# Third layer of a four-layer graph network: who computes the values, the remainders and the third words of the edge messages, in which batches, and how the dot products are summed

## The chip, the cores and the metric

The kernel runs on one core of one Trainium2 chip. The metric is the device time of one execution in microseconds; a version's time is the median of several runs. Beside the timed runs there is one profiled execution, whose trace gives every row shown here.

## The reference, cut to what matters

Four graph layers run one after the other on 6250 nodes of 64 features and 200000 edges, each followed by a residual sum and a layer norm. The change touches the third layer only:

```python
Wh = h @ W + b
sc = softplus(deg_coeff[0] * deg_v + deg_coeff[1])
Wr = Wh[row]; Wc = Wh[col]
dot = sum(Wr * Wc, axis=-1)
sim = dot / maximum(nr * nc, EPS)          # nr, nc: norms of Wr and Wc
base = adj_v * sc * (row != col)
prop_pos = segment_sum((base * relu(sim))[:, None] * Wc, row)
prop_neg = segment_sum((base * -relu(-sim))[:, None] * Wc, row)
coeff = softmax(coeff_param); scale = softplus(scale_param)
return scale * (coeff[0] * prop_pos + coeff[1] * prop_neg + coeff[2] * Wh)
```

## The kernel before, in words

The nodes are padded to 49 blocks of 128. Edges lie sorted into the 49 x 49 pairs of a row block and a column block, with up to 128 edge slots in each pair. A step `n` of the third layer takes 7 pairs (`G`) of one row block `j`; 7 steps (`NQ`) make a block, 343 steps (`NG`) the layer. All engines run loops over `n`, each in its own order written out by hand, and meet by semaphores only. What one step does:

- SyncE loads the index rows of the 7 pairs, spread to all 128 partitions, into a ring `rw` of six (L1142), and the one-hot matrices of the row ends (`OSD`) into a ring `osp` of 16 (L1150).
- `columns` turns the index rows into one-hot matrices: every third step on ScalarE in two passes (Abs L1232, Relu L1234), the others on VectorE in one (`is_equal`, L1284).
- `ends` on TensorE (L1192, L1199) picks, by products with the one-hot matrices, the 65 numbers (64 features and the inverse norm) of each edge's column end and row end. The table `Ws` holds each number as three bf16 words, so there are 3 x 7 matmuls for each end. Two PSUM buffers stand for each end; the next but one step waits until they are read (`c_ev`, `r_used`).
- ScalarE copies the column ends to `Wc` in SBUF (L1242), which has room for two blocks.
- `products` on VectorE multiplies the row ends in PSUM with `Wc` (L1292) and then sums the 64 features of each edge (L1294), step by step. After the seventh step `coefficient(j)` makes the edge weights of the whole block (L1302 to L1312).
- `values` multiplies `Wc` with the weights, in fp32: pairs 0 to 2 of a step on ScalarE (`KA` = 3, L1251), pairs 3 to 6 on GpSimd (L1169). The results go to word 0 of a ring `V3` of four step buffers, each with three fp32 planes. The upper 16 bits of a plane are the bf16 word that TensorE reads (`S3`).
- The remainder, value less its first word, goes to plane 1: pairs 0 to 2 on VectorE (`remainder`, L1316, at the head of VectorE's loop), pairs 3 to 6 on GpSimd (L1174). The third word, remainder less its own upper half, is made by GpSimd for all seven pairs (L1179).
- `spread` on TensorE (L1211) multiplies the three words with the one-hot row ends and sums the 49 pairs of a block in PSUM.
- VectorE adds the three sums into `X` after each block (L1332, L1334; "collect" below). After each seventh block come the layer norm of seven blocks (`normalise`, L852 to L866, with ScalarE's square root L871), the projection for the fourth layer on TensorE (L936, L945), and its attention rows (L877 to L883).

In loop `n` GpSimd handles the values of step n-8, the remainder of n-9 and the third word of n-10; TensorE does `ends` for n+1 and spreads n-11; VectorE collects the block that ended at n-12.

Of the kernel before, what the change touches and what calls it, by code (L numbers as in the profile page):

```python
# [9 lines left out]
BF16 = mybir.dt.bfloat16  # L10
# [43 lines left out]
def gnn_kernel(nc, x, src, dst, eattr, ew, ew2, W1n, b1n, W1r, Wl1, bl1, W2n, b2n, W2r, Wl2, bl2,  # L54
               W2g, b2g, dcoef, cpar, spar, W3, watt, bias3, out):
    with ExitStack() as ctx:
# [1045 lines left out]
        rows_s = part(2 * G * 64 * NR, G * D).rearrange("p (k f) -> p k f", f=D)  # L1102
        pc = [[ps[4 + i][:, 256 + 64 * x_:256 + 64 * x_ + NB] for x_ in range(3)] for i in range(2)]
        pcs = [ps[4 + i][:, 448:512] for i in range(2)]
        v3parts = [EDG[:, 3 * G * D * i:3 * G * D * (i + 1)] for i in range(4)]
        V3 = [v.rearrange("p (s k f) -> p s k f", s=3, f=D) for v in v3parts]
        S3 = [v.bitcast(BF16).rearrange("p (s k f h) -> p s k f h", s=3, f=D, h=2)[:, :, :, :, 1] for v in v3parts]
        o3 = 2 * G * 64 * NR + 2 * G * D
        osp = [part(o3 + 448 * i, 448) for i in range(7)] + [EDG[:, 12 * G * D + 448 * i:12 * G * D + 448 * (i + 1)] for i in range(9)]
# [10 lines left out]
        rem3, low3, rem3p = on(hid, NB), on(relu, NB), on(outp, NB)  # L1120
        p3_t, p3_ev, p3_mm, p3_out = sem("p3_t"), sem("p3_ev"), sem("p3_mm"), sem("p3_out")
        att, t5_st, ax_st = sem("att"), sem("t5_st"), sem("ax_st")
        NLAST = 49 * (NGB - 1) + 63 + 10 + 4 * (GB - 1) + 1
# [5 lines left out]
        def due3(n):  # L1129

            g, s = divmod(n - 63, 49)
# [29 lines left out]
        def pairs3_pool(pool):  # L1161
            for n in range(NLAST):
                m = n - 8
                if 0 <= m < NG:
                    j, i0 = m // NQ, G * (m % NQ)
                    pool.wait_ge(coef.at, j + 1)
                    if m >= 4:
                        pool.wait_ge(spr.at, m - 3)
                    vm_p.by(pool.tensor_tensor(V3[m % 4][:, 0, KA:G, :], Wc[:, j % 2, i0 + KA:i0 + G, 0:D],  # L1169
                                               bc(edge[:, 6 + j % 2, i0 + KA:i0 + G].unsqueeze(2), [P, G - KA, D]), ALU.mult))  # L1170
                m = n - 9
                if 0 <= m < NG:
                    pool.wait_ge(vm_p.at, m + 1)
                    rem3p.by(pool.tensor_tensor(V3[m % 4][:, 1, KA:G, :], V3[m % 4][:, 0, KA:G, :], S3[m % 4][:, 0, KA:G, :], ALU.subtract))  # L1174
                m = n - 10
                if 0 <= m < NG:
                    pool.wait_ge(rem3p.at, rem3p.o + m + 1)
                    pool.wait_ge(rem3.at, rem3.o + m + 1)
                    low3.by(pool.tensor_tensor(V3[m % 4][:, 2, :, :], V3[m % 4][:, 1, :, :], S3[m % 4][:, 1, :, :], ALU.subtract))  # L1179

        def pairs3_pe(pe):
# [21 lines left out]
            def spread(m):  # L1203
                j = m // NQ
                if j >= 2:
                    pe.wait_ge(coll.at, j - 1)
                pe.wait_ge(os_ld[m % 4].at, 16 * (m // 4 + 1))
                pe.wait_ge(low3.at, low3.o + m + 1)
                for k in range(G):
                    i = G * (m % NQ) + k  # L1210
                    ins = pe.matmul(ps[4 + j % 2][:, 0:3 * D], OSn[m % NOS][:, k, :], S3[m % 4][:, :, k, :], start=(i == 0), stop=(i == NB - 1))  # L1211
                spr.by(ins)
# [3 lines left out]
            for n in range(NLAST):  # L1216
                if n + 1 < NG:
                    ends(n + 1)
                if 0 <= n - 11 < NG:
                    spread(n - 11)  # L1220
                b, g, _ = due3(n)
                if b is not None:
                    project_pe(pe, b, W3s, (6, 7), 2 * NGB + b // GB + 1, p3_t, p3_ev, p3_mm, p3_out)
                if g is not None:
                    project_mm(pe, GB * g + GB - 1, W3s, (6, 7), p3_ev, p3_mm, p3_out)

        def pairs3_act(act):
# [8 lines left out]
            def ends(n):  # L1236
                h, j, i0 = n % 2, n // NQ, G * (n % NQ)
                act.wait_ge(c_got.at, n + 1)
                if j >= 2:
                    act.wait_ge(vm_a.at, n - 2 * NQ + 1)  # L1240
                    act.wait_ge(vm_p.at, n - 2 * NQ + 1)
                c_ev.by(act.activation(Wc[:, j % 2, i0:i0 + G, :], ps[h][:, 0:65 * G].rearrange("p (k f) -> p k f", f=65), ACT.Copy))  # L1242

            def values(m):
# [3 lines left out]
                if m >= 4:  # L1248
                    act.wait_ge(spr.at, m - 3)
                for k in range(KA):  # L1250
                    ins = act.activation(V3[m % 4][:, 0, k, :], Wc[:, j % 2, i0 + k, 0:D], ACT.Copy, scale=edge[:, 6 + j % 2, i0 + k:i0 + k + 1])  # L1251
# [9 lines left out]
            for n in range(NLAST):  # L1261
# [6 lines left out]
                if 0 <= n - 12 < NG and (n - 12) % (NQ * GB) == NQ * GB - 1:  # L1268
                    j = (n - 12) // NQ
# [9 lines left out]
        def pairs3_dve(dve):  # L1279
# [6 lines left out]
            def products(n):  # L1286
# [33 lines left out]
            for n in range(NLAST):  # L1320
                if 0 <= n - 9 < NG:
                    remainder(n - 9)
# [6 lines left out]
                if 0 <= n - 12 < NG and (n - 12) % NQ == NQ - 1:  # L1329
                    j = (n - 12) // NQ  # L1330
# [1007 lines left out]
```

## Time and profile before

| what | value |
|---|---|
| median of 3 runs | 3815.82 us (3812.74 to 3816.24) |
| profiled execution, its own time | 3803.94 us |
| span of its trace | 3802.2 us |
| granted TensorE clock, mean | 0.93 of full speed |
| busy: TensorE / VectorE / ScalarE / GpSimd | 79% / 82% / 57% / 36% of the span |
| third layer, first to last multiplication of `products` | 1875.3 to 2819.0 us |

The span is what the trace covers; the profiled execution took 1.7 us more than its span, and lies 11.9 us below the median of the runs. Busy shares are means over the four layers, which have different limits; the third layer is one stage of about 970 us among them.

### The profile page before, as it was taken

Reading aid. Unit: us, or ns where it says so; the run is one execution under the profiler, and the core shown is the slowest. Engines: PE = TensorE matmul, PEld = TensorE weight load, DVE = VectorE, ACT = ScalarE, POOL = GpSimd, SP = SyncE. Lnnn points to the kernel's source line nnn. Section 1 sums busy time; section 2 is a strip of 40 time slices with the busy share of each in tenths; the row PEclk is TensorE's granted clock in tenths of the full one; section 3 lists DMA queues with packets and bytes.
Section 4 is the critical chain, followed back from the end, with each engine's and each line's share of the span. In section 5 each row is a group of like instructions: output and inputs, shape, how many; then the busy total and the mean of one; then the engine's idle time right before and its main releaser. Section 6 shows DMA issues by size and latency. Waiting matters only on the chain.

```text
span 3802.2 us, 124955 instructions
## 1 busy us (share of the span) xinstructions
PE 3011.9 (79%) x50473; PEld 2686.6 (71%) x50473; DVE 3118.7 (82%) x6534; ACT 2164.2 (57%) x5758; POOL 1355.7 (36%) x1644
## 2 busy tenths in 40 slices
PE   0288888888888869999778777787776888888786
PEld 0177777777777759899677777777766777777775
DVE  7599999999999933223599999999977889888996
ACT  5323333333333320000388888888866888888887
POOL 2000000000000000000088887887883555555554
PEclk9999999999999989999899999999986878888887
DMA  8156666666666689898687777777747888888884
GB/s 216 55 157 207 207 208 208 209 210 209 207 210 208 214 284 380 344 339 323 232 269 239 253 250 242 250 256 232 247 157 248 265 260 272 269 270 260 270 270 141
DMA packets 655934, 907.61 MB, mean 239 GB/s; under 512 B 363977, under 2 KB 587882, under 8 KB 636411
## 3 DMA queue, kind: packets, MB, share of 16 engines
q1 hardware_dynamic: 633240, 800.64, 65.5%
q10 hardware_dynamic: 19763, 94.38, 6.5%
q8 instruction: 406, 6.65, 0.7%
q0 software_dynamic: 2352, 4.52, 0.6%
q14 instruction: 173, 1.42, 0.1%
HBM read 651.96 MB, written 247.40 MB: 237 GB/s over the span
## 4 chain that ended last, share of the span: by engine, by line
DVE 37%; PE 31%; DMA 9%; issue 8%; ACT 7%; SPq 2%; POOL 1%; ACTq 0%; DVEq 0%; POOLq 0%
PE ps L630 7%; PE ps L976 7%; DVE U L758 5%; DMA U<-AD 3%; DVE A L1292 3%; DVE EDG L781 3%; DVE EDG L1316 3%; DMA A<-ROWS 3%; DMA T<-ROWS 3%; DVE U L1284 3%; PE ps L1199 2%; DVE U L1666 2%; DVE EDG L1671 2%; ACT U L546 2%; PE ps L1211 2%
## 5 line engine op out<-in xcount | busy, mean ns | idle before, releaser
L546 ACT ACTIVATE U<-ps 128x512 bf16<-128x512 f32 (+1 forms) x637 | 359.1, 573 | 666.0 <-PE ps L642 664.5
L1169 POOL TENSOR_TENSOR EDG<-U,edge 128x256 f32<-128x256 f32 x343 | 244.1, 712 | 780.4 <-DVE edge L1312 678.6
L1491 ACT ACTIVATE U<-U,T 128x65 f32<-128x65 f32 x1806 | 459.7, 340 | 76.4 <-PE ps L1582 65.5
L491 POOL DMA_INDIRECT U<-REC,nod x49 | 45.0, 918 | 1163.5 <-PE ps L586 1042.5
L976 PE MATMUL ps<-U 128*128 128x192 bf16 x4802 | 416.9, 248 | 30.8 <-DMA U<-AD 30.5
L1199 PE MATMUL ps<-U 128*128 128x65 bf16 x7203 | 296.8, 198 | 173.4 <-DVE A L1292 171.5
L976 PEld LDWEIGHTS ps<-U 128*128 128x128 bf16 x4802 | 401.9, 98 | 39.3 <-DMA U<-AD 35.9
L781 DVE TENSOR_TENSOR EDG<-edge,EDG 128x896 bf16<-128x896 bf16 x686 | 407.8, 620 | 10.0 <-DMA OSD<-EDG 9.1
L1199 PEld LDWEIGHTS ps<-U 128*128 128x128 bf16 x7203 | 258.0, 100 | 195.8 <-DVE A L1292 191.0
L1519 POOL TENSOR_TENSOR U<-U 128x455 f32<-128x455 f32 x258 | 275.8, 1069 | 296.2 <-DVE U L1666 296.2
L655 PE MATMUL ps<-EDG,U 128*128 128x193 bf16 x2401 | 312.9, 252 | 62.3 <-ACT U L546 40.8
L630 PE MATMUL ps<-U 128*128 128x98 bf16 (+1 forms) x5292 | 341.8, 224 | 0.3 <-DVE U L758 0.3
L1179 POOL TENSOR_TENSOR EDG<-EDG 128x448 f32<-128x448 f32 x343 | 332.4, 969 | 26.0 <-DVE EDG L1316 26.0
L630 PEld LDWEIGHTS ps<-U 128*128 128x128 bf16 x5292 | 328.2, 98 | 5.3 <-DVE U L758 0.8
L1192 PE MATMUL ps<-U 128*128 128x65 bf16 x7203 | 295.5, 197 | 12.9 <-ACT U L1234 8.0
L758 DVE TENSOR_TENSOR U<-U 128x882 bf16<-128x882 bf16 x528 | 295.5, 614 | 0.0
L1192 PEld LDWEIGHTS ps<-U 128*128 128x128 bf16 x7203 | 277.4, 100 | 18.4 <-issue 10.5
L1251 ACT ACTIVATE EDG<-U,edge 128x64 f32<-128x64 f32 x1029 | 279.8, 338 | 11.0 <-PE ps L1211 8.6
L655 PEld LDWEIGHTS ps<-EDG,U 128*128 128x128 bf16 x2401 | 181.3, 99 | 132.3 <-ACT U L546 120.5
L1068 DVE TENSOR_REDUCE A<-ps 128x64 f32<-128x192 f32 x98 | 34.3, 355 | 290.4 <-PE ps L976 290.2
L642 PE MATMUL ps<-EDG 128*128 128x128 bf16 x2401 | 245.8, 222 | 30.5 <-DVE EDG L781 30.4
L1174 POOL TENSOR_TENSOR EDG<-EDG 128x256 f32<-128x256 f32 x343 | 257.7, 751 | 0.0
(299 smaller groups left out, 7148.5 us busy)
## 6 DMA issues: line engine op xcount, KB each, us to landing
U<-AD SPq DMA_DIRECT2D x98, 1568.0 KB, 8.5
U<-ROWS SPq DMA_DIRECT2D x343, 448.0 KB, 4.6
OND<-EDG SPq DMA_DIRECT2D x343, 224.0 KB, 2.3
OSD<-EDG SPq DMA_DIRECT2D x343, 224.0 KB, 3.1
AD<-U ACTq DMA_DIRECT2D x49, 1568.0 KB, 6.4
EDG<-ROWS SPq DMA_DIRECT2D x343, 224.0 KB, 5.0
U<-OND SPq DMA_DIRECT2D x303, 224.0 KB, 5.2
EDG<-OSD SPq DMA_DIRECT2D x189, 224.0 KB, 4.8
```

Source lines behind the costliest of these rows:

```text
L546: ev4.by(act.activation(prow[i % NPW][:, P * g:P * (g + m)], ps[4 + gg % 2][:, 0:P * m], ACT.Copy))
L630: ins = pe.matmul(ps[3][:, o:o + NB * (f1 - f0)], w_, FR[h][:, c, f0:f1, :, k], start=(h + c + k + f0 == 0), stop=(last and f0 == 0))
L655: ins = pe.matmul(ps[6][:, 0:XW], prow[i % NPW][:, P * j:P * j + P], Xs[:, j, :], start=(j == 0), stop=(j == NB - 1))
L758: ins = dve.tensor_tensor(FR[h][:, :, f, :, :], OH[j % 2][:, HC * h:HC * h + HC, :, :], bc(L_[j % NL][:, 2 + f, HC * h:HC * h + HC, :].uns ...
L781: ins = dve.tensor_tensor(o_[r].rearrange("p c (r k) -> p c r k", k=2), bc(r1v.unsqueeze(1), [P, 7, D, 2]), bc(sdb[i % 2][:, s, 7 * b:7 * ...
L976: ins = pe.matmul(ps[q][:, 0:192], arow[r][:, P * j:P * j + P], (XsB if p else XsA)[:, j, :, :].rearrange("p s f -> p (s f)"), start=(j == ...
L1179: low3.by(pool.tensor_tensor(V3[m % 4][:, 2, :, :], V3[m % 4][:, 1, :, :], S3[m % 4][:, 1, :, :], ALU.subtract))
L1192: ins = pe.matmul(ps[h][:, 65 * k:65 * k + 65], rw[r][:, 2 * P * k + P:2 * P * k + 2 * P], Ws[:, i0 + k, s_, 0:65], start=(s_ == 0), stop= ...
L1199: ins = pe.matmul(ps[2 + h][:, 65 * k:65 * k + 65], rw[r][:, 2 * P * k:2 * P * k + P], Ws[:, j, s_, 0:65], start=(s_ == 0), stop=(s_ == 2))
L1251: ins = act.activation(V3[m % 4][:, 0, k, :], Wc[:, j % 2, i0 + k, 0:D], ACT.Copy, scale=edge[:, 6 + j % 2, i0 + k:i0 + k + 1])
L1491: ins = act.activation(V4[k % NV][:, 0, c, :], H[d % 3][:, s, :], ACT.Copy, scale=a4[d % 2][:, s:s + 1])
L1519: look.by(pool.tensor_tensor(V4[k % NV][:, 2, :, :], V4[k % NV][:, 1, :, :], S4[k % NV][:, 1, :, :], ALU.subtract))
```

## The change

GpSimd takes over the remainders of all seven pairs, and works on two steps at a time: one instruction for the values of two steps (two where the steps lie in different blocks), one for their remainders, one for their third words. ScalarE still makes the values of pairs 0 to 2. GpSimd's loop is no longer over `n` but over pairs of steps `u`; the values of `u` are issued ahead of the remainders of `u-1`, and the third words wait for the remainders just ahead of them. The ring `V3` has six buffers, which leave room for 13 one-hot buffers where there were 16. VectorE has no remainder any more, and it sums the features of a block in three pieces (after steps 1, 3 and 6 of the block: 14, 14 and 21 pairs). TensorE's spread, VectorE's collect and ScalarE's square root come one step later in their loops. `Wc` and `edge` are freed by pairs of steps, where GpSimd is the reader.

```diff
+        NV3 = 6
+        VD = EDG[:, 0:3 * G * D * NV3].rearrange("p (v s e) -> p v s e", v=NV3, s=3)
+        VH = EDG[:, 0:3 * G * D * NV3].bitcast(BF16).rearrange("p (v s e h) -> p v s e h", v=NV3, s=3, h=2)[:, :, :, :, 1]
-        v3parts = [EDG[:, 3 * G * D * i:3 * G * D * (i + 1)] for i in range(4)]
+        v3parts = [EDG[:, 3 * G * D * i:3 * G * D * (i + 1)] for i in range(NV3)]
...
-        osp = [part(o3 + 448 * i, 448) for i in range(7)] + [EDG[:, 12 * G * D + 448 * i:12 * G * D + 448 * (i + 1)] for i in range(9)]
+        osp = [part(o3 + 448 * i, 448) for i in range(8)] + [EDG[:, e3 + 448 * i:e3 + 448 * (i + 1)] for i in range(3)] \
+            + [MISC[:, 448 * i:448 * (i + 1)] for i in range(2)]
...
+        DOTS = {1: 0, 3: 2, 6: 4}
+        def twos(m):
+
+            return m // 2 + 1
...
         def pairs3_pool(pool):
-            for n in range(NLAST):
-                m = n - 8
-                if 0 <= m < NG:
-                    j, i0 = m // NQ, G * (m % NQ)
-                    pool.wait_ge(coef.at, j + 1)
-                    if m >= 4:
-                        pool.wait_ge(spr.at, m - 3)
-                    vm_p.by(pool.tensor_tensor(V3[m % 4][:, 0, KA:G, :], Wc[:, j % 2, i0 + KA:i0 + G, 0:D],
-                                               bc(edge[:, 6 + j % 2, i0 + KA:i0 + G].unsqueeze(2), [P, G - KA, D]), ALU.mult))
-                m = n - 9
-                if 0 <= m < NG:
-                    pool.wait_ge(vm_p.at, m + 1)
-                    rem3p.by(pool.tensor_tensor(V3[m % 4][:, 1, KA:G, :], V3[m % 4][:, 0, KA:G, :], S3[m % 4][:, 0, KA:G, :], ALU.subtract))
-                m = n - 10
-                if 0 <= m < NG:
-                    pool.wait_ge(rem3p.at, rem3p.o + m + 1)
-                    pool.wait_ge(rem3.at, rem3.o + m + 1)
-                    low3.by(pool.tensor_tensor(V3[m % 4][:, 2, :, :], V3[m % 4][:, 1, :, :], S3[m % 4][:, 1, :, :], ALU.subtract))
+            def values(u):
+
+                ms = [m for m in (2 * u, 2 * u + 1) if m < NG]
+                if 2 * u >= NV3:
+                    pool.wait_ge(spr.at, ms[-1] - NV3 + 1)
+                pool.wait_ge(coef.at, ms[-1] // NQ + 1)
+                one = len(ms) == 2 and ms[0] // NQ == ms[1] // NQ
+                for m0, w in ((ms[0], 2),) if one else ((m, 1) for m in ms):
+                    j, i0, v = m0 // NQ, G * (m0 % NQ), m0 % NV3
+                    W_ = Wc[:, j % 2, i0:i0 + w * G, 0:D].rearrange("p (w k) f -> p w k f", w=w)[:, :, KA:G, :]
+                    c_ = edge[:, 6 + j % 2, i0:i0 + w * G].rearrange("p (w k) -> p w k", w=w)[:, :, KA:G]
+                    ins = pool.tensor_tensor(VD[:, v:v + w, 0, KA * D:G * D].rearrange("p w (k f) -> p w k f", f=D), W_,
+                                             bc(c_.unsqueeze(3), [P, w, G - KA, D]), ALU.mult)
+                vm_p.by(ins)
+
+            def rests(u):
+                v, w = 2 * u % NV3, min(2, NG - 2 * u)
+                pool.wait_ge(vm_a.at, 2 * u + w)
+                pool.wait_ge(vm_p.at, u + 1)
+                rem3.by(pool.tensor_tensor(VD[:, v:v + w, 1, :], VD[:, v:v + w, 0, :], VH[:, v:v + w, 0, :], ALU.subtract))
+                pool.wait_ge(rem3.at, rem3.o + u + 1)
+                low3.by(pool.tensor_tensor(VD[:, v:v + w, 2, :], VD[:, v:v + w, 1, :], VH[:, v:v + w, 1, :], ALU.subtract))
+
+            for u in range(NU + 1):
+                if u < NU:
+                    values(u)
+                if u:
+                    rests(u - 1)
...
-                pe.wait_ge(low3.at, low3.o + m + 1)
+                pe.wait_ge(low3.at, low3.o + twos(m))
...
-                if 0 <= n - 11 < NG:
-                    spread(n - 11)
+                if 0 <= n - 12 < NG:
+                    spread(n - 12)
...
-                    act.wait_ge(vm_p.at, n - 2 * NQ + 1)
+                    act.wait_ge(vm_p.at, twos(n - 2 * NQ))
...
-                if m >= 4:
-                    act.wait_ge(spr.at, m - 3)
+                if m >= NV3:
+                    act.wait_ge(spr.at, m - NV3 + 1)
...
-                dve.wait_ge(r_used.at, n + 1)
-                dvf.by(dve.tensor_reduce(edge[:, 2 + j % 2, i0:i0 + G], pr[:, i0:i0 + G, 0:D], AX, ALU.add))
+                s = n % NQ
+                if s in DOTS:
+                    i1 = G * DOTS[s]
+                    dve.wait_ge(r_used.at, n + 1)
+                    dvf.by(dve.tensor_reduce(edge[:, 2 + j % 2, i1:i0 + G], pr[:, i1:i0 + G, 0:D], AX, ALU.add))
...
-            def remainder(m):
-                dve.wait_ge(vm_a.at, m + 1)
-                rem3.by(dve.tensor_tensor(V3[m % 4][:, 1, 0:KA, :], V3[m % 4][:, 0, 0:KA, :], S3[m % 4][:, 0, 0:KA, :], ALU.subtract))
...
-                if 0 <= n - 9 < NG:
-                    remainder(n - 9)
...
-                if 0 <= n - 12 < NG and (n - 12) % NQ == NQ - 1:
-                    j = (n - 12) // NQ
+                if 0 <= n - 13 < NG and (n - 13) % NQ == NQ - 1:
+                    j = (n - 13) // NQ
```

## Rows read from the trace of the kernel before

**Rows 1.** Third layer's wait view, 1860 to 2850 us: total, times, longest (us).

```profile
PE ps L1199 <- DVE A L1292: 171.5, 129, 5.8
...
POOL EDG L1169 <- PE ps L1211: 101.4, 118, 2.1
...
DVE EDG L1316 <- ACT EDG L1251: 31.2, 31, 2.2
```

**Rows 2.** Windows view: length, busy of PE, PEld, DVE, ACT, POOL, clock, DMA.

```profile
2200.00:2300.00 100.00, 79.26 (x1787) 75.92 (x1788) 96.16 (x177) 84.82 (x173) 84.34 (x109) 0.93 0.76 250
```

**Rows 3.** View of one line, VectorE's product: ns min/median/max, first and last start.

```profile
L1292 DVE TENSOR_TENSOR A<-ps,U x343: 616/619/633, 1875.3 to 2819.0; 128x455 f32<-128x455 f32 x172
```

**Rows 4.** Timeline of VectorE, two steps and a coefficient: start, duration (us).

```profile
2310.29 0.62 DVE L1294 TENSOR_REDUCE edge<-A 128x7 f32<-128x448 f32 x1
2310.83 0.68 DVE L1284 TENSOR_SCALAR U<-U,iotap 128x1792 bf16<-128x1792 bf16 x1
2311.42 0.35 DVE L1316 TENSOR_TENSOR EDG<-EDG 128x192 f32<-128x192 f32 x1
2311.69 0.63 DVE L1292 TENSOR_TENSOR A<-ps,U 128x455 f32<-128x455 f32 x1
2312.35 0.62 DVE L1294 TENSOR_REDUCE edge<-A 128x7 f32<-128x448 f32 x1
...
2314.53 0.95 DVE L1284 TENSOR_SCALAR U<-U,iotap 128x1792 bf16<-128x1792 bf16 x1
```

**Rows 5.** Timeline of VectorE, a collect and a layer norm: start, duration.

```profile
2303.61 0.36 DVE L1332 TENSOR_REDUCE ps<-ps 128x64 f32<-128x192 f32 x1
...
2304.26 0.62 DVE L852 TENSOR_REDUCE nod<-X 128x7 f32<-128x448 f32 x1
...
2309.36 0.36 DVE L1316 TENSOR_TENSOR EDG<-EDG 128x192 f32<-128x192 f32 x1
```

**Rows 6.** Groups of VectorE's instructions, 1900 to 2800 us: busy us, mean ns, idle.

```profile
L1316 DVE TENSOR_TENSOR EDG<-EDG 128x192 f32<-128x192 f32 x323 | 204.8, 634 | 22.7 <-ACT EDG L1251 21.9
...
L1284 DVE TENSOR_SCALAR U<-U,iotap 128x1792 bf16<-128x1792 bf16 x215 | 176.2, 820 | 0.0
```

**Rows 7.** Timeline of GpSimd beside VectorE: start, duration.

```profile
2220.53 0.93 POOL L1179 TENSOR_TENSOR EDG<-EDG 128x448 f32<-128x448 f32 x1
2220.64 1.30 DVE L1284 TENSOR_SCALAR U<-U,iotap 128x1792 bf16<-128x1792 bf16 x1
...
2301.29 0.99 POOL L1169 TENSOR_TENSOR EDG<-U,edge 128x256 f32<-128x256 f32 x1
```

**Rows 8.** Views of two GpSimd lines: ns min/median/max, first and last start.

```profile
L1174 POOL TENSOR_TENSOR EDG<-EDG x343: 605/722/1104, 1890.4 to 2837.2; 128x256 f32<-128x256 f32 x172
...
L1179 POOL TENSOR_TENSOR EDG<-EDG x343: 925/929/1409, 1893.7 to 2838.6; 128x448 f32<-128x448 f32 x172
```

**Rows 9.** Groups of GpSimd's instructions, whole span: busy us, mean ns, idle.

```profile
L1519 POOL TENSOR_TENSOR U<-U 128x455 f32<-128x455 f32 x258 | 275.8, 1069 | 296.2 <-DVE U L1666 296.2
...
L1512 POOL TENSOR_SCALAR MISC<-T 49x129 f32<-49x129 f32 x49 | 37.1, 758 | 4.3
```

**Rows 10.** Timeline of ScalarE: start, duration.

```profile
2308.34 0.53 ACT L1242 ACTIVATE U<-ps 128x455 f32<-128x455 f32 x1
...
2309.48 0.53 ACT L1242 ACTIVATE U<-ps 128x455 f32<-128x455 f32 x1
...
2315.12 1.78 ACT L1232 ACTIVATE U<-U,negp 128x1792 bf16<-128x1792 bf16 x1
...
2318.54 0.25 ACT L952 ACTIVATE MISC<-ps 64x128 f32<-64x128 f32 x1
```

**Rows 11.** Timeline of TensorE, one step to the next: start, duration.

```profile
2300.47 0.83 PE L1192 MATMUL ps<-U 128*128 128x65 bf16 x21
...
2302.39 0.83 PE L1192 MATMUL ps<-U 128*128 128x65 bf16 x21
```

**Rows 12.** View of the coefficients' last line: ns, first and last start.

```profile
L1312 DVE TENSOR_TENSOR edge<-ps,E x49: 234/238/245, 1888.6 to 2821.4; 128x49 f32<-128x49 f32 x49
```

More of the change, by code:

```diff
@@ L1118, in gnn_kernel @@
         os_ld = [sem(f"os_ld{i}") for i in range(4)]
-        rem3, low3, rem3p = on(hid, NB), on(relu, NB), on(outp, NB)
+        rem3, low3 = on(hid, NB), on(relu, NB)
+        NU = (NG + 1) // 2
+        DOTS = {1: 0, 3: 2, 6: 4}
         p3_t, p3_ev, p3_mm, p3_out = sem("p3_t"), sem("p3_ev"), sem("p3_mm"), sem("p3_out")
         att, t5_st, ax_st = sem("att"), sem("t5_st"), sem("ax_st")
-        NLAST = 49 * (NGB - 1) + 63 + 10 + 4 * (GB - 1) + 1
+        NLAST = 49 * (NGB - 1) + 64 + 10 + 4 * (GB - 1) + 1
+        def twos(m):
+            return m // 2 + 1
         def by_act(n):
@@ L1129, in due3 @@
         def due3(n):
-            g, s = divmod(n - 63, 49)
+            g, s = divmod(n - 64, 49)
             if g < 0 or g >= NGB:
@@ L1207, in spread @@
                 pe.wait_ge(os_ld[m % 4].at, 16 * (m // 4 + 1))
-                pe.wait_ge(low3.at, low3.o + m + 1)
+                pe.wait_ge(low3.at, low3.o + twos(m))
                 for k in range(G):
                     i = G * (m % NQ) + k
-                    ins = pe.matmul(ps[4 + j % 2][:, 0:3 * D], OSn[m % NOS][:, k, :], S3[m % 4][:, :, k, :], start=(i == 0), stop=(i == NB - 1))
+                    ins = pe.matmul(ps[4 + j % 2][:, 0:3 * D], OSn[m % NOS][:, k, :], S3[m % NV3][:, :, k, :], start=(i == 0), stop=(i == NB - 1))
                 spr.by(ins)
@@ L1247, in values @@
                 act.wait_ge(c_ev.at, m + 1)
-                if m >= 4:
-                    act.wait_ge(spr.at, m - 3)
+                if m >= NV3:
+                    act.wait_ge(spr.at, m - NV3 + 1)
                 for k in range(KA):
-                    ins = act.activation(V3[m % 4][:, 0, k, :], Wc[:, j % 2, i0 + k, 0:D], ACT.Copy, scale=edge[:, 6 + j % 2, i0 + k:i0 + k + 1])
+                    ins = act.activation(V3[m % NV3][:, 0, k, :], Wc[:, j % 2, i0 + k, 0:D], ACT.Copy, scale=edge[:, 6 + j % 2, i0 + k:i0 + k + 1])
                 vm_a.by(ins)
@@ L1267, in pairs3_act @@
                     columns(n + 4)
-                if 0 <= n - 12 < NG and (n - 12) % (NQ * GB) == NQ * GB - 1:
-                    j = (n - 12) // NQ
+                if 0 <= n - 13 < NG and (n - 13) % (NQ * GB) == NQ * GB - 1:
+                    j = (n - 13) // NQ
                     square_root(act, slice(j - GB + 1, j + 1), ln_i, ln_o)
@@ L1310, in coefficient @@
                     dve.wait_ge(vm_a.at, NQ * (j - 1))
-                    dve.wait_ge(vm_p.at, NQ * (j - 1))
+                    dve.wait_ge(vm_p.at, twos(NQ * (j - 1) - 1))
                 coef.by(dve.tensor_tensor(d_, both, E3v[:, :, j, 2], ALU.mult))
-            def remainder(m):
-                dve.wait_ge(vm_a.at, m + 1)
-                rem3.by(dve.tensor_tensor(V3[m % 4][:, 1, 0:KA, :], V3[m % 4][:, 0, 0:KA, :], S3[m % 4][:, 0, 0:KA, :], ALU.subtract))
             for n in range(4):
@@ L1328, in pairs3_dve @@
                     columns(n + 4)
-                if 0 <= n - 12 < NG and (n - 12) % NQ == NQ - 1:
-                    j = (n - 12) // NQ
+                if 0 <= n - 13 < NG and (n - 13) % NQ == NQ - 1:
+                    j = (n - 13) // NQ
                     dve.wait_ge(spr.at, NQ * (j + 1))
```

3 lines of the change are left out of this document (2 added, 1 removed).

## Prediction

> **What bounds the kernel now.** I looked for the third layer first, in the view of the product line: its 343 multiplications begin between 1875.3 and 2819.0 us [rows 3], so a step takes 943.7 / 342 = 2.759 us. The windows view of that stage shows VectorE busy 96%, ScalarE and GpSimd near 84.5%, TensorE's weight loads 76%, at a granted clock of 0.93 [rows 2]. High busy shares everywhere don't name a limit; the waits do. TensorE waits 171.5 us for VectorE's product, GpSimd 101.4 us for TensorE's spread, and VectorE only 31.2 us, for ScalarE's values [rows 1]. So VectorE is paced by its own work; the others wait in turn.
>
> The timeline then gives its work, from start to start where nothing holds it [rows 4]: product to sum 0.66, sum to mask 0.54, mask to remainder 0.59 (in two of three steps: 0.39), remainder to the next product 0.27. The stretch from the last sum of a block to the next mask is 2.18, so a coefficient adds 1.64 a block, 0.23 a step. Collect takes 0.65 a block and the layer norm 5.10 in 49 steps [rows 5]: 0.09 and 0.10. The attention rows, four instructions the size of the 0.62 us sum [rows 4], are 0.05. Together 2.33. On top come delays inside instructions: the remainder takes 0.634 on the mean where 0.35 is possible, the mask 0.820 for 0.68 [rows 6, 4], together 0.28 + 0.09. The sum is 2.70, and with the 31.2 us of waits (0.09 a step) 2.79, 1% above the measured step.
>
> **The delays are a lock.** A 448-element subtraction on GpSimd begins at 2220.53 and is recorded for 0.93; the mask that follows it by 0.11 takes 1.30 instead of 0.68 [rows 7, 4]. It ran, then, from 2221.26, some 0.20 before GpSimd's record ends. The other way round, GpSimd's 256 elements take 0.99 behind a mask, against 0.605 at best [rows 7, 8]: 0.38 lost. The Trainium skill, SBUF — State Buffer, section "Who interferes with whom", has the rule: two SBUF inputs or a two-port mode on VectorE share an exclusive lock with GpSimd, and who starts first keeps it for the whole instruction. The trace agrees, with 1.30 against 0.68, but for the last 0.20 us of GpSimd's record. The rule speaks against this change, which makes GpSimd's instructions twice as long; that is rival D.
>
> **The change part by part, GpSimd.** 256 elements cost 0.605 and 448 cost 0.925 at best [rows 8]: 1.667 ns an element and 0.18 fixed. A pair of steps after: values 512 elements 1.03, remainders 896 elements 1.67, third words 1.67; in all 4.37, or 2.19 a step where it was 0.605 + 0.605 + 0.925 = 2.14. The 192 elements more in each step are nearly paid by half as many instructions. The third words now wait for the instruction just ahead; the nearest row of such a wait on GpSimd is 4.3 us in 49 [rows 9], 0.09. Masks take the lock 1.33 times a pair at 0.38: 0.51. Layer norm and attention rows take it some five times in 49 steps: 5 x 0.38 x 2 / 49 = 0.08. A pair is 5.05, a step 2.52. Below, collisions could all fall into gaps (4.46, 2.23 a step). Above, long instructions could cost more an element (rival E).
>
> The Trainium skill, GPSIMD Engine Reference, section "Elementwise — side-by-side cycle accounting", measures 4497 ns for 2048 elements with two inputs, 2.196 ns each. By it the pair's 2304 elements cost 5.06 in place of 4.37. The rows at 1.667 ns differ, and I go by them.
>
> **VectorE.** The remainder goes, 0.27 and its delay of 0.28, and with it the wait for ScalarE. Sums: 0.62 for 448 elements against 0.36 for 192 [rows 4, 5] is 1.016 ns an element, so pieces of 896, 896 and 1344 elements cost 1.00 + 1.00 + 1.45 = 3.45 a block where seven cost 3.78. Four products a block are not followed by a sum that waits for them (0.66 becomes about 0.54). Together 0.81 a block, 0.12 a step. Left: 2.33 - 0.27 - 0.12 = 1.94. The mask's wait for the lock grows. For a mask that comes at any time it is the sum of squared holds over twice the period. Before, holds of 0.405, 0.405 and 0.725 (records less 0.20) in 2.759 give 0.155, and 0.14 is measured. After, 0.83, 1.47 and 1.47 in 5.05 give 0.50, times two thirds 0.33. VectorE comes to 2.27.
>
> **The others.** ScalarE keeps its work: copy and three values 1.14 from one copy to the next, two passes 3.42 every third step [rows 10], in all 2.28, with the projection's copies about 2.33. TensorE goes round in 1.92 at full speed [rows 11]. SyncE's loads are the same; 13 one-hot buffers for 16 leave the load some ten steps ahead of its spread. The index loads wait for `r_used` as before. A coefficient comes 1.45 - 1.00 = 0.45 us later than with even pieces, but values for it are wanted some two steps after it, so I cost this at nothing; if that cover is gone, it is rival C. The step by which spread and collect come later costs nothing in the middle.
>
> **The end.** The last coefficient is ready at 2821.6 [rows 12] and the last third word before at 2838.6 + 0.9 [rows 8], 17.9 us later. After, the remainders of the steps ahead stand behind values that wait for this coefficient: four values (3.7) and five pairs of subtractions (four at 3.43, a single one 1.95), 19.4. That is 1.5 us lost, once. The start is no worse than that.
>
> **The sum.** GpSimd has the most work, 2.52. The engine that sets the pace has waited 0.09 a step until now, and I leave it that: 2.61. Saved: 343 x (2.759 - 2.61) = 51, less 1.5, about 50 us. The profiled execution took 3803.94 us, 1.7 more than its span of 3802.2; 50 less is 3754. The median of the runs, 3815.82, is 11.9 higher than that execution, so the forecast for a median is 3766. What a measurement of this kernel can tell from no change is 0.2%, 3808 to 3823.
>
> **The rivals.**
> A, the forecast: GpSimd paces the layer at 2.50 to 2.72 a step. For it: GpSimd is busy 84.34% of the stage [rows 2], 2.33 of 2.759 a step with its delays, and has nearly nothing left over for more elements. Its own range is 3725 to 3805. Chance 0.57.
> B, larger gain: the collisions fall into the gaps of GpSimd, and ScalarE paces at 2.33 + 0.09 = 2.42. 343 x 0.339 - 1.5 = 115: 3701 (3670 without waits). For it: two more buffers take away the 101.4 us that GpSimd waits for spreads. Against: a mask in front of GpSimd cost 0.38 even while GpSimd had gaps. Chance 0.14.
> C, no change: GpSimd issues the values of `u` ahead of the remainders of `u-1`, so while the former wait for a coefficient, spreads of finished values wait too. A stall of 7 x (2.759 - 2.61) = 1.0 us a block eats the gain: 3817. For it: sum and coefficient, 1.45 + 1.64, now stand one behind the other at the end of each block. Against: a coefficient is needed only some steps before its spread, and six buffers hold three pairs. Chance 0.12.
> D, slower: masks wait behind the long subtractions nearly always at their start, and VectorE remains the limit. The limit is a mean wait of (2.759 - 0.09 - 1.94) / 0.667 = 1.09 us, where 1.47 is the most. At 1.28, halfway, a step is 1.94 + 0.85 + 0.09 = 2.88: 42 + 1.5 slower, 3860 (3905 at 1.47). For it: the mask's order against GpSimd's is not chance, and the remainder's mean delay, 0.28, was above the 0.155 of a random arrival. Against: 0.50 expected. Chance 0.11.
> E, slower: an element costs more in long instructions. At the mean of the 455-element rows of the fourth layer, 1069 ns [rows 9], it is 2.35 ns: 2304 elements make 5.41 a pair, collisions in it, 2.71 + 0.09 = 2.80 a step, 14 + 1.5 slower: 3831. It decides from (2 x 2.67 - 0.68 - 0.53) / 2304 = 1.79 ns uncollided. The figure of the skill's GpSimd page lies above that point. Against: one line through 256 and 448 elements at 1.667. Chance 0.06.
>
> **How the numbers follow.** Faster by over 0.2%: A and B, and a part of C: 0.72. Within 0.2%: most of C and the upper edge of A, 0.11. Slower: D and E, 0.17. The range runs from 3710, inside B, to 3835, past E; about one in ten lies outside on each side.
>
> **What would show it.** After, GpSimd's 512 elements should take 1.03 and its 896 elements 1.67 at best, with 0.38 steps above; its idle time should be mostly gone, and TensorE should wait for its third words at the spread instead of for VectorE's product. VectorE should be idle a tenth of the time, with masks at 1.2 on the mean (0.68 + 0.50), and 896-element sums at 1.08. Products 2.61 apart over the layer are A; 2.42 with ScalarE never idle is B; GpSimd waiting at its values for the coefficient is C; masks above 1.77 on the mean are D; 896 elements above 1.78 uncollided are E. The prediction is wrong if the layer's products are not nearer to each other than 2.75, or if the first two layers or the fourth move by over 5 us.

## Result, and the profile after

The changed kernel takes 3799.92 us (median of 5 runs, 3789.3 to 3801.42) against 3815.82; the ratio is 0.9947, with a 95% interval of 0.9934 to 0.9961. By the medians that is 16 us faster, by the ratio some 20. The forecast was 3766, about 50 us faster. The direction and the range held; the size was less than half of what was forecast.

The profiled executions hide even that: 3800.19 us after, 3803.94 before. Read by stage, the third layer is 24 us shorter. From its first product to the start of the fourth layer (VectorE's first instruction of it) it lasts from 1875.3 to 2857.5 us before and from 1879.7 to 2837.6 after. The fourth layer, which the change doesn't touch, takes 944.7 us in the trace of before and 960.9 in that of after. These are the shortest and the longest of the fourteen traces of this study: the four kernels with the old third layer took 944.7 to 955.8, the ten with the new one 949.7 to 960.9. Most of the 16 us is therefore the spread between executions; that the change costs a few us there is not excluded.

The view of the product line after (ns min/median/max, first and last start), to be held against [rows 3], and the page's busy shares:

```profile
L1313 DVE TENSOR_TENSOR A<-ps,U x343: 614/623/636, 1879.7 to 2794.2; 128x455 f32<-128x455 f32 x172
```

```profile
PE 3009.2 (79%) x50473; PEld 2692.7 (71%) x50473; DVE 3001.6 (79%) x5995; ACT 2163.3 (57%) x5758; POOL 1374.2 (36%) x1155
```

A step is 914.5 / 342 = 2.674 us, where 2.61 was forecast and 2.759 was measured before.

The groups of the stage after, 1900 to 2780 us (count, busy us, mean ns, idle):

```profile
L1194 POOL TENSOR_TENSOR EDG<-EDG 128x896 f32<-128x896 f32 x163 | 299.5, 1837 | 12.8
L1192 POOL TENSOR_TENSOR EDG<-EDG 128x896 f32<-128x896 f32 x163 | 289.6, 1777 | 14.1 <-ACT EDG L1272 13.9
...
L1305 DVE TENSOR_SCALAR U<-U,iotap 128x1792 bf16<-128x1792 bf16 x217 | 250.3, 1154 | 0.0
...
L1184 POOL TENSOR_TENSOR EDG<-U,edge 128x512 f32<-128x512 f32 x139 | 166.9, 1201 | 39.3 <-PE ps L1232 27.2 <-DVE edge L1336 12.1
...
L1318 DVE TENSOR_REDUCE edge<-A 128x14 f32<-128x896 f32 x93 | 101.0, 1086 | 3.2
```

Every price of the forecast is here. Two steps of GpSimd, in one block, are 1.20 + 1.78 + 1.84 = 4.82 us (5.05 less the wait of 0.09 was 4.96), the mask is 1.15 on the mean (1.18 forecast), the sum of 896 elements 1.086 (1.08). So the loss is not in a price. The waits after, 1900 to 2760 us (total, times, longest), show where to look:

```profile
PE ps L1232 <- POOL EDG L1194: 86.1, 94, 2.2
...
DVE A L1313 <- ACT U L1263: 79.1, 49, 3.2
ACT U L1263 <- PE ps L1213: 74.7, 79, 6.0
PE ps L1220 <- DVE A L1313: 72.2, 49, 5.4
POOL EDG L1184 <- DVE edge L1336: 50.8, 20, 6.2
POOL EDG L1184 <- PE ps L1232: 27.4, 21, 5.7
ACT nod L871 <- DVE nod L862: 22.3, 6, 6.3
...
DVE U L877 <- ACT T L1277: 14.3, 5, 4.8
```

As forecast, TensorE waits for GpSimd's third words at the spread. VectorE's own idle time is now mostly a wait for ScalarE's copy of the column ends (79.1 us), and ScalarE waits for TensorE's products of them (74.7 us), which in TensorE's order come behind the spread. But TensorE still waits 72.2 us for VectorE's product, and GpSimd, the engine that should set the pace, stands idle for 50.8 us until VectorE has a coefficient. Some of these waits are over 5 us long, two whole steps. The long ones lie where `normalise` and `attention_rows` stand. VectorE's timeline around the first layer norm of the stage, then ScalarE's, GpSimd's and TensorE's (start, duration, idle before):

```profile
2029.36 0.22 DVE L1352 TENSOR_TENSOR X<-X,ps 128x64 f32<-128x64 f32 x1
2029.61 0.62 DVE L852 TENSOR_REDUCE nod<-X 128x7 f32<-128x448 f32 x1
...
2030.64 1.43 DVE L856 TENSOR_TENSOR X<-X,nod 128x448 f32<-128x448 f32 x1
2032.10 1.98 DVE L858 TENSOR_TENSOR T<-X 128x448 f32<-128x448 f32 x1
...
2034.77 0.88 DVE L862 TENSOR_SCALAR nod<-nod 128x7 f32<-128x7 f32 x1
...
2036.82 0.63 DVE L1313 TENSOR_TENSOR A<-ps,U 128x455 f32<-128x455 f32 x1
```

```profile
2035.68 0.21 ACT L871 ACTIVATE nod<-nod 128x7 f32<-128x7 f32 x1 [6.28 <-DVE nod L862]
```

```profile
2040.54 1.05 POOL L1184 TENSOR_TENSOR EDG<-U,edge 128x512 f32<-128x512 f32 x1 [4.92 <-DVE edge L1336]
```

```profile
2031.33 0.82 PE L1213 MATMUL ps<-U 128*128 128x65 bf16 x21
2037.51 1.33 PE L1220 MATMUL ps<-U 128*128 128x65 bf16 x21 [5.36 <-DVE A L1313]
```

This layer norm takes VectorE 7.2 us, where the one of [rows 5] took 5.1; the six that stand among the steps take 5.7 to 7.6 after and 4.8 to 5.4 before. Its operations wait for GpSimd's 896-element instructions (L858 takes 1.98, where it took 0.62 at the least). TensorE runs out of free buffers and stands for 5.36 us, ScalarE stands for 6.28 in the square root, and GpSimd, a little later, for 4.92 until the next coefficient. When TensorE starts again, 21 matmuls take 1.33 instead of 0.82 us. The windows view of the 4.5 us behind the pause and of 6 us soon after (the column after the five engines is the granted clock) shows why, half the clock:

```profile
2037.50:2042.00 4.50, 4.49 (x68) 4.35 (x69) 4.29 (x9) 4.47 (x8) 1.37 (x2) 0.50 0.45 129
2044.00:2050.00 6.00, 4.72 (x97) 4.09 (x94) 3.98 (x7) 5.97 (x13) 5.92 (x4) 1.00 0.86 276
```

The attention rows do the same again, since VectorE meets them in its order before ScalarE has made the last projection copy (VectorE's timeline):

```profile
2059.99 0.63 DVE L1313 TENSOR_TENSOR A<-ps,U 128x455 f32<-128x455 f32 x1 [0.51 <-PE ps L1220]
...
2066.57 1.41 DVE L877 TENSOR_TENSOR U<-T,war 128x448 f32<-128x448 f32 x1 [4.83 <-ACT T L1277]
...
2069.86 0.62 DVE L1313 TENSOR_TENSOR A<-ps,U 128x455 f32<-128x455 f32 x1
```

Two products lie 9.87 us apart there. The lower clock alone is not where the gain went: from 1900 to 2700 us the windows view gives a mean granted clock of 0.95 before and 0.96 after.

Three theories came out of this. Theory 1: between the layer norms GpSimd paces the layer as forecast, and the gain is lost in the stretches where VectorE stops in one piece. Theory 2: GpSimd's own order, values ahead of finished remainders, loses the time. Theory 3: the longer hold of the lock makes VectorE late everywhere.

### The profile page after: what moved, and what is told of

It is laid out like the page before. It is cut to its first block, busy times and chain, and to the rows that moved or that the text cites. A ratio compares the mean times of both kernels' runs of the same rounds, so it can differ in the third digit from the quotient of the medians.

```text
span 3798.5 us, 123583 instructions
## 1 busy us (share of the span) xinstructions
PE 3009.2 (79%) x50473; PEld 2692.7 (71%) x50473; DVE 3001.6 (79%) x5995; ACT 2163.3 (57%) x5758; POOL 1374.2 (36%) x1155
## 4 chain that ended last, share of the span: by engine, by line
DVE 32%; PE 30%; DMA 11%; issue 9%; ACT 9%; POOL 6%; SPq 2%; ACTq 0%; DVEq 0%; POOLq 0%
PE ps L630 8%; PE ps L976 7%; DVE U L758 5%; DMA U<-AD 3%; DMA A<-ROWS 3%; DVE EDG L781 3%; POOL EDG L1192 3%; DMA T<-ROWS 3%; POOL EDG L1184 2%; ACT U L1253 2%; DVE U L1684 2%; SPq L1433 2%; DVE EDG L1689 2%; ACT U L546 2%; PE ps L1590 1%
## 5 line engine op out<-in xcount | busy, mean ns | idle before, releaser
L1184 POOL TENSOR_TENSOR EDG<-U,edge 128x512 f32<-128x512 f32 (+1 forms) x196 | 213.2, 1093 | 740.9 <-DVE edge L1336 712.5
L1220 PE MATMUL ps<-U 128*128 128x65 bf16 x7203 | 290.5, 196 | 75.6 <-DVE A L1313 74.9
L1194 POOL TENSOR_TENSOR EDG<-EDG 128x896 f32<-128x896 f32 (+1 forms) x172 | 314.1, 1826 | 13.5
L1192 POOL TENSOR_TENSOR EDG<-EDG 128x896 f32<-128x896 f32 (+1 forms) x172 | 304.0, 1767 | 14.1 <-ACT EDG L1272 13.9
L1213 PE MATMUL ps<-U 128*128 128x65 bf16 x7203 | 293.0, 196 | 13.6 <-ACT U L1255 8.0
L1313 DVE TENSOR_TENSOR A<-ps,U 128x455 f32<-128x455 f32 x343 | 210.8, 624 | 111.6 <-ACT U L1263 91.2
```

Of the source, the lines that this page charges most:

```text
L1184: ins = pool.tensor_tensor(VD[:, v:v + w, 0, KA * D:G * D].rearrange("p w (k f) -> p w k f", f=D), W_, bc(c_.unsqueeze(3), [P, w, G - KA, ...
L1192: rem3.by(pool.tensor_tensor(VD[:, v:v + w, 1, :], VD[:, v:v + w, 0, :], VH[:, v:v + w, 0, :], ALU.subtract))
L1194: low3.by(pool.tensor_tensor(VD[:, v:v + w, 2, :], VD[:, v:v + w, 1, :], VH[:, v:v + w, 1, :], ALU.subtract))
L1213: ins = pe.matmul(ps[h][:, 65 * k:65 * k + 65], rw[r][:, 2 * P * k + P:2 * P * k + 2 * P], Ws[:, i0 + k, s_, 0:65], start=(s_ == 0), stop= ...
L1220: ins = pe.matmul(ps[2 + h][:, 65 * k:65 * k + 65], rw[r][:, 2 * P * k:2 * P * k + P], Ws[:, j, s_, 0:65], start=(s_ == 0), stop=(s_ == 2))
```

## Experiments

Twelve kernels ran. Times are medians beside runs of the kernel before on the same chip; "step" is the distance from the first to the last product over 342.

**1 and 2. Layer norms out of the loops.** The same edit in both kernels: layer norms, projection and attention rows behind the loops. On VectorE:

```diff
-                    if j % GB == GB - 1:
-                        dve.wait_ge(coll.at, j + 1)
-                        normalise(dve, slice(j - GB + 1, j + 1), dvf, ln_i, ln_o, normed)
+            dve.wait_ge(coll.at, NB)
+            for g in range(NGB):
+                normalise(dve, slice(GB * g, GB * g + GB), dvf, ln_i, ln_o, normed)
+            for n in range(NLAST):
                 _, g, _ = due3(n)
+                if g:
+                    dve.wait_ge(att.at, g)
```

> The kernel after, with the layer norms, the projection and the attention rows of all seven groups moved behind the loops of the third layer (same work, same result, other place). The measure is the distance of the products from the first to the last over 342 steps, 2.674 us in the kernel after. Theory 1 (the layer norm and attention stretches hold VectorE and ScalarE, so GpSimd runs dry in them as much as VectorE did before; between them the pace is GpSimd's): 2.53, within 0.03. Theory 2 (GpSimd's own order, values that wait for a coefficient ahead of finished remainders, costs the time everywhere): about 2.62, hardly less. Theory 3 (longer locks make VectorE late everywhere): 2.60 to 2.65.

> The same move in the kernel before, whose steps take 2.759 us. Theory 1: 2.60, within 0.03, so the change is worth only some 0.07 a step (24 us in the layer) where no layer norm stands in the loops. If the move is worth clearly less here than in the kernel after (under 0.10 a step), the change made the layer norms dearer; if clearly more (over 0.20), it hid a part of them, as the forecast had it.

The product lines of the two, after and before:

```profile
L1314 DVE TENSOR_TENSOR A<-ps,U x343: 614/622/635, 1881.2 to 2731.5; 128x455 f32<-128x455 f32 x172
```

```profile
L1293 DVE TENSOR_TENSOR A<-ps,U x343: 616/619/633, 1878.4 to 2762.3; 128x455 f32<-128x455 f32 x172
```

That is 2.486 and 2.584 a step. (The whole takes no less, 3800.24 and 3830.96 us in one run each, since the moved work now stands alone behind the loops.) Their windows view, 2000 to 2700 us, after and before:

```profile
2000.00:2700.00 700.00, 571.73 (x13716) 554.01 (x13713) 600.61 (x863) 644.74 (x1309) 669.22 (x440) 0.99 0.83 278
```

```profile
2000.00:2700.00 700.00, 568.06 (x13181) 543.96 (x13178) 670.34 (x1259) 623.88 (x1257) 631.08 (x808) 0.97 0.80 267
```

Without layer norms the limit has moved as the forecast said: VectorE is busy 670 of 700 us before, GpSimd 669 of 700 after. The change is worth 0.098 a step here, 34 us in the layer. What the layer norms, projection and attention rows add in the loops is 2.759 - 2.584 = 0.175 a step before and 2.674 - 2.486 = 0.188 after. The change hid none of it. In 49 steps the 0.188 makes 9.2 us, about what VectorE's pieces take by themselves: 7.0 us on the mean for a layer norm and 2.6 for the attention rows where nothing holds them. Theory 1 gave 2.53 and 2.60, each within 0.03: the second came, and the first was missed by 0.014 on the fast side. Theories 2 and 3 gave 2.60 or more for the first and fall.

**3. Layer norm in three parts** (in the kernel after), in three loops; the root one loop after the second part:

```diff
-                    if j % GB == GB - 1:
+                for q in range(3):
+                    m = n - 13 - (0, 1, 3)[q]
+                    if 0 <= m < NG and m % (NQ * GB) == NQ * GB - 1:
+                        j = m // NQ
...
-                        normalise(dve, slice(j - GB + 1, j + 1), dvf, ln_i, ln_o, normed)
-                _, g, _ = due3(n)
+                        normalise_part(dve, q, slice(j - GB + 1, j + 1), dvf, ln_i, ln_o, normed)
+                _, g, _ = due3(n - 1)
```

> The kernel after, with each layer norm cut into three parts in three different loops, ScalarE's square root a loop after the second part, the last part a loop after that, and the attention rows one loop after the last projection copy, so that neither ScalarE nor VectorE stands waiting for the other. Theory 1, with the wait as the cause: steps of 2.56 to 2.61, 20 to 40 us faster than the kernel after (3760 to 3780 us). Theory 1, with VectorE's instructions themselves as the cause: 2.65 to 2.68, under 8 us. Theory 2: no change, 3795 to 3805. Theory 3: no change.

Measured: 3786.18 us, ratio 0.9913 (0.9899 to 0.9927), 2.644 a step: 14 us faster than the kernel after, which lies between the two forms of theory 1 (20 to 40 us, or under 8). The second part had come to lie in the step of the coefficient, and TensorE still stood up to 5.8 us.

**4. GpSimd's order.** Remainders ahead of the values where those begin a block:

```diff
             for u in range(NU + 1):
+                fresh = u and u < NU and ((2 * u) % NQ == 0 or (2 * u + 1) % NQ == 0)
+                if fresh:
+                    rests(u - 1)
                 if u < NU:
                     values(u)
-                if u:
+                if u and not fresh:
                     rests(u - 1)
```

> The kernel after, with GpSimd's remainders and third words of the steps ahead issued before the values wherever these begin a new block and so wait for its coefficient. Theory 2: GpSimd's 51 us of waits for a coefficient no longer hold finished work up, steps of 2.58 to 2.62, 15 to 30 us faster (3770 to 3785 us). Theory 1: under 5 us either way, as the wait returns behind the remainders. Theory 3: no change.

Measured: 3795.13 us, ratio 0.9933 (0.9917 to 0.9950), 2.676 a step. The whole layer is no shorter, so theory 2 falls a second time. GpSimd's wait for the coefficient fell from 50.8 to 3.7 us, but its wait for ScalarE's values rose from 13.1 to 49.9. Steps 14 to 56, ahead of the first layer norm, took (2015.73 - 1913.16) / 42 = 2.442 where they took (2016.03 - 1909.94) / 42 = 2.526. How much a stretch of 42 steps says can be seen from kernels that run the same code in it: 2.526 in the kernel after and in experiments 1 and 3, 2.492 in experiment 5; and 2.595 to 2.665 in the kernel before and its three variants.

**5 and 6. Parts in light steps**, without and with that order. Three parts two loops apart, attention rows in two halves (against experiment 3):

```diff
-                    m = n - 13 - (0, 1, 3)[q]
+                    m = n - 13 - (2, 4, 6)[q]
...
-                _, g, _ = due3(n - 1)
-                if g is not None:
-                    dve.wait_ge(p3_out.at, GB * g + GB)
-                    attention_rows(dve, slice(GB * g, GB * g + GB), dvf, att, rows_s)
+                for q in range(2):
+                    _, g, _ = due3(n - 2 - 2 * q)
+                    if g is not None:
...
```

> The split of the first try put the second part of a layer norm into the step that already holds the 1344-element sum and the coefficient. Here the three parts stand two loops apart in light steps (block steps 0, 2 and 4), the square root five loops after the collect's, and the attention rows come in two halves, two and four loops after the last projection copy. Theory 1 (VectorE stopping for longer than TensorE's two PSUM buffers can bridge): steps of 2.55 to 2.60 where the kernel after has 2.674 and the first split 2.644; 3755 to 3775 us. If the layer norm's work itself is what costs, as in theory 3 through the lock, no better than the first split: 2.63 to 2.65, 3783 to 3790.

> The same with GpSimd's remainders ahead of the values where these wait for a new block's coefficient. That order made the steps before the first layer norm 2.443 instead of 2.526, and was worth nothing in the whole, since the layer norms ate it. If they are what eats it, it now shows: 2.48 to 2.53 a step, 8 to 25 us below the split alone. If the gain was an accident of the first blocks: within 5 us of the split alone.

Measured: 3770.81 us, ratio 0.9876 (0.9855 to 0.9896), 2.622 a step; with the order 3770.04 us, ratio 0.9868 (0.9849 to 0.9887), 2.610. The cut leaves the work as it was and moves it to other steps. By the medians it gives 29 us over the kernel after, by the steps of the layer 0.052 x 342 = 18, and TensorE's longest wait for VectorE's product falls from 5.4 to 2.9 us; so it is the stop, not only the instructions, that cost. It was less than theory 1 expected in steps (2.55 to 2.60): of the 0.188 the cut gives 0.052 back, and 2.622 is still 0.136 above 2.486. The order brought under 1 us more. By what was written ahead its gain ahead of the first layer norm was an accident of the first blocks, and here these steps took 2.474 with it and 2.492 without.

**7. The first cut in the kernel before**, as in experiment 3.

> The first split in the kernel before. Theory 1 has VectorE as the limit there in every step, so that cutting up its layer norm frees little but its wait for the root, 2.2 us in each of six groups: 5 to 15 us faster, 3800 to 3812. If it is worth as much as or more than in the kernel after (14 us), the split is a gain of its own and says nothing on where the change's gain went.

Measured: 3802.84 us, ratio 0.9959 (0.9943 to 0.9974), 2.721 a step: 15 us, as much as in the kernel after. By what was written ahead, the first cut says nothing on the change. The wait for the root of 2.2 us a group, from which its gain was expected, is not there: VectorE waits 1.6 us for it in all six groups of the kernel before. What the cut shortens in both kernels is the time that ScalarE stands in its square root, waiting for VectorE's second part: from 24.5 to 8.8 us in the kernel before, from 22.3 to 15.2 after. That the gain comes from there is not shown.

**8. The second cut in the kernel before**, in the same loops as in experiment 5.

> The second split, in the same loops as in the kernel after, put into the kernel before. The kernel after gained 29 us by it. Theory 1 (the change took work from VectorE, but what stands in one piece on VectorE's path ate that gain): VectorE stays the limit here and the layer norm's work stays on it, so 2.69 to 2.72 a step, 3795 to 3803 us, and the change is worth 25 to 32 us with cut layer norms against 16 to 20 with whole ones. The rival (the split is a gain of its own and the same in both kernels): 2.67 a step or less, 3785 to 3791.

Measured: 3808.17 us, ratio 0.9969 (0.9956 to 0.9982), 2.724 a step. That is 12 us by the ratio and 0.035 a step; theory 1 had 3795 to 3803 and 2.69 to 2.72, its rival 3791 or less and 2.67 or less. Here the second cut is no better than the first, while in the kernel after it brought 0.022 a step and 15 us more. It fits that VectorE is still the limit before, so that its work can be moved but not hidden. With whole layer norms the change is worth 0.9947; with cut ones 0.9876 / 0.9969 = 0.9907, some 35 us instead of 20. By the steps the difference is smaller: 35 us in the layer instead of 29. The product line of experiment 5, then of experiment 8:

```profile
L1335 DVE TENSOR_TENSOR A<-ps,U x343: 612/623/634, 1877.7 to 2774.5; 128x455 f32<-128x455 f32 x172
```

```profile
L1314 DVE TENSOR_TENSOR A<-ps,U x343: 616/619/633, 1879.9 to 2811.4; 128x455 f32<-128x455 f32 x172
```

**9. Masks that hardly take the lock.**

```diff
-                    hot_d.by(dve.tensor_scalar(rw[r], rw[r], iotap[:, 0:1], None, ALU.is_equal))
+                    dve.memset(rw[r][:, 128:2 * G * P], 0.0)
+                    hot_d.by(dve.tensor_scalar(rw[r][:, 0:128], rw[r][:, 0:128], iotap[:, 0:1], None, ALU.is_equal))
```

> The kernel after with VectorE's masks shortened to the first 128 of 1792 columns and the rest set to zero, so most edges are left out and the result is not the layer's. VectorE then hardly takes the lock. Steps 14 to 56, before the first layer norm, take 2.526 in the kernel after. Theory 1 (GpSimd with its lock losses paces these steps): 2.33 to 2.43, GpSimd's 896 elements near 1.68 on the mean. If another engine or the waits between them pace these steps: 2.48 to 2.53. Over the whole layer theory 1 expects the layer norms still to cost 0.13 to 0.19 a step.

The kernel leaves out most edges: VectorE's masks compare only the first 128 of their 1792 columns. GpSimd's groups, 1900 to 2760 us, then VectorE's:

```profile
L1194 POOL TENSOR_TENSOR EDG<-EDG 128x896 f32<-128x896 f32 x162 | 275.8, 1702 | 12.7
L1192 POOL TENSOR_TENSOR EDG<-EDG 128x896 f32<-128x896 f32 x162 | 273.3, 1687 | 22.7 <-ACT EDG L1272 21.8
```

```profile
L1305 DVE MEMSET U<- 128x832 uint32 x216 | 162.4, 752 | 24.2 <-DMA U<-ROWS 0.4
L1306 DVE TENSOR_SCALAR U<-U,iotap 128x128 bf16<-128x128 bf16 x216 | 159.8, 742 | 0.0
```

The instructions fall from 1.84 and 1.78 to 1.70 and 1.69 us, and steps 14 to 56 from 2.526 to (2012.69 - 1910.95) / 42 = 2.422. VectorE got no lighter by the edit: a mask now costs it 0.75 + 0.74 us, where it cost 1.15. So GpSimd's lock losses are real and cost time there, 0.07 a step at the least by the spread under experiment 4. Over the whole layer the step is 2.633, only 0.041 less. That is 0.211 above 2.422, somewhat more than the 0.13 to 0.19 that theory 1 gave for the layer norms; only experiments 1 and 2 measure that term by itself.

**10. One step at a time.** GpSimd's two-step instructions undone into six:

```diff
-                one = len(ms) == 2 and ms[0] // NQ == ms[1] // NQ
+                one = False
...
-                rem3.by(pool.tensor_tensor(VD[:, v:v + w, 1, :], VD[:, v:v + w, 0, :], VH[:, v:v + w, 0, :], ALU.subtract))
+                for x_ in range(v, v + w):
+                    ins = pool.tensor_tensor(VD[:, x_, 1, :], VD[:, x_, 0, :], VH[:, x_, 0, :], ALU.subtract)
+                rem3.by(ins)
...
```

> The kernel after with GpSimd's three instructions for two steps undone into six for one step each, in the same order. By the forecast's price, 0.18 us fixed for each instruction and the same time an element, a pair costs 0.54 more, and more gaps for VectorE's masks. If GpSimd paces the steps between the layer norms: 2.62 to 2.80 there (2.526 in the kernel after in steps 14 to 56), 25 to 60 us slower, at or above the kernel before. If another engine paces them or the fixed price overlaps: under 2.56, under 10 us.

Measured: 3825.2 us, ratio 1.0016 (1.0004 to 1.0027), 2.758 a step, 2.667 in steps 14 to 56. GpSimd's groups, 1900 to 2780 us:

```profile
L1197 POOL TENSOR_TENSOR EDG<-EDG 128x448 f32<-128x448 f32 x314 | 324.6, 1054 | 12.3
L1193 POOL TENSOR_TENSOR EDG<-EDG 128x448 f32<-128x448 f32 x316 | 308.1, 994 | 7.7 <-ACT EDG L1276 7.7
L1184 POOL TENSOR_TENSOR EDG<-U,edge 128x256 f32<-128x256 f32 x314 | 211.9, 694 | 31.0 <-DVE edge L1340 22.3 <-PE ps L1236 8.4
```

Two steps are 2 x (1.054 + 0.994 + 0.694) = 5.48 us instead of 4.82; the fixed part and its extra collisions are 0.33 of GpSimd's time a step. Without the batching the move of the remainders to GpSimd is worth nothing; it is the batching that pays for it.

**11. Sums after each step again:** `DOTS = {s: s for s in range(NQ)}`.

> The kernel after with the dot products summed after each step again. The forecast took 0.12 a step off VectorE for the three pieces, but VectorE is idle a tenth of the time now. If it is GpSimd and the layer norms that set the time: no change beyond 5 us, or a few us faster since the coefficient comes 0.45 us earlier after its last step. If VectorE's load counts in the steps: 10 to 30 us slower.

Measured: 3797.97 us, ratio 0.9944 (0.9927 to 0.9960), 2.683 a step. The three pieces neither help nor hurt.

**12. Load moved between engines,** on the kernel of experiment 6: `KA = 4`, and ScalarE's masks in steps with `n % 4 == 0` instead of `n % 3 == 0`.

> The second split with GpSimd's order changed, and the load moved between engines: ScalarE makes the masks of every fourth step instead of every third (0.29 a step less) and four of seven pairs' values instead of three (0.27 more), VectorE makes more masks, GpSimd 64 elements a step less (0.11). If GpSimd's load is what counts still: 2.54 to 2.58 a step where the split with order has 2.610, 10 to 25 us faster, 3747 to 3762. If ScalarE or the lock (one mask more in twelve steps) counts as much: within 6 us.

Measured: 3761.5 us, ratio 0.9843 (0.9828 to 0.9858), 2.585 a step: 8.5 us below experiment 6. That is just short of what a limit on GpSimd gave (10 to 25 us, 2.54 to 2.58) and above the 6 us of its rival; three loads were moved at once, and which of them did it is not shown. It is the fastest version of the study, 1.6% below the kernel before.

## Why the prediction was wrong

- **Limit before, VectorE: right.** 670 of 700 us busy in experiment 2, and the second cut, which only moves its work, gained nothing there over the first (experiments 7 and 8).
- **The lock: right.** Masks of 1.15 us (1.18 forecast); GpSimd's subtractions are 0.09 and 0.14 us shorter on the mean where masks hardly take the lock (experiment 9). The mean wait of the masks, 1.15 - 0.68 = 0.47, stayed far from the 1.09 us of rival D.
- **GpSimd's price and the new limit: right, and a little high.** 4.82 us busy for two steps, and 95.6% busy in experiment 1. The 0.09 of waits that I added to it was too much: 2.486 was measured where the forecast, without its share for layer norms, had 2.61 - 0.04 = 2.57. Rival E's dearer elements did not come: 896 elements take 1.68 uncollided, 1.87 ns each with the fixed part. The Trainium skill, GPSIMD Engine Reference, section "Elementwise — side-by-side cycle accounting", measured 4497 ns for a `tensor_tensor` addition of 2048 fp32 elements, from which 2.196 ns an element is worked out. The 1.87 ns here stays below that; no run here has 2048 elements in one instruction.
- **The step that failed: "Layer norm and attention rows take it some five times in 49 steps: 5 x 0.38 x 2 / 49 = 0.08"**, in a pair, so 0.04 us a step, as all that they cost once GpSimd sets the pace. Behind it stands VectorE's sum, where 5.10 us in 49 steps became 0.10 and went under in 2.27 against 2.52. An engine's slack is a mean; a layer norm is 7.2 us in one piece, and TensorE can run ahead of VectorE by two PSUM buffers, GpSimd by the coefficients at hand. The runs give 0.188 a step in that term's place, with the projection in it (experiment 1), 64 us in the layer instead of 14. That is 50 us too little in the sum; the pace between the layer norms, 0.084 better than forecast, gave 29 back. Seen from the gain: of the forecast's 0.149 a step, 0.11 was that layer norm and attention rows go from 0.15 on VectorE to 0.04, and 0.04 was all the rest. The runs gave 0.175 - 0.188 = -0.013 for the first and 0.098 for the rest. So the right direction was luck as far as the forecast's main term goes: the gain came from what it had put at 0.04. How the 0.188 comes about is shown in part: cutting VectorE's pieces up gave 0.052 of it back (experiment 5).
- **Rival C** (values ahead of remainders): the wait is there, 50.8 us, but it is where VectorE's stops end up. Experiment 1 has 20 us of it, and experiment 4 took it down to 3.7 without a gain in the whole.
- **The coefficient 0.45 us later, at nothing:** right by experiment 11, within its noise: 3797.97 against 3799.92 us. That experiment also shows that the 0.12 a step taken off VectorE is worth nothing in this kernel.
- **The end:** the last third word came 21.4 us after the last coefficient (19.4 forecast, 17.9 before), so 3.5 us were lost there and not 1.5.
- **The last sign:** the prediction calls itself wrong if the fourth layer moves by over 5 us. It moved by 16.2, but the sign was badly chosen: between the kernel before and its three variants, with the same fourth layer, it moved by 11.

Open: what is left of 0.136 a step in experiment 5. The projection's copies on ScalarE and its matmuls on TensorE come in the same stretches, and in experiment 1 ScalarE was busy 645 of 700 us and TensorE 572; what they cost was not measured by itself.

## What to carry to other kernels

Before work in the middle of a pipeline is counted as hidden under an engine's mean slack, hold its length in one piece against what the buffers let the neighbours run ahead: here two steps of 2.5 us against 7.2. Where an engine has slack, cut long rare work into parts and put them into the light steps: that paid 18 us in the layer where VectorE had slack, and 12 where it was the limit. And read a gain by stage: here untouched work of another layer differed by 16 us between two traces, as much as the change is worth.

## What the runs showed of the hardware

The lock reaches the smallest instructions: VectorE's 7 numbers a partition (L862) took 0.88 us behind a 448 x 2 subtraction of GpSimd, where they took 0.17 before. With the longer waits of L854, L856 and L858 the layer norm became 2 us longer, without a change to any of its lines; its two reductions kept their 0.62. After 5.36 us of idle time TensorE ran at the lower of its two clock levels (0.50 granted, 1.2 of 2.4 GHz) until about 2042 us, with 1.33 us for 21 matmuls instead of 0.82. The clock fell in the same way behind the stop of each of the six layer norms among the steps, so these were paid a second time. It also fell after shorter pauses (at 2220 us after one of 2.18), and in the kernel before no less often.
